# A graph layer and a gated feed-forward net on one core: the last net moved from all 6250 rows to the 3124 chosen ones

## The diff under test

Six things change. (1) The stages `out_1`, `out_1b`, `out_2`, `y_out` and the transposes of `norm_out` leave the "last" pass; the gates move to "old", right behind `norm_out`. (2) `norm_out` writes into a tile `picked` of 513 values per row (normalized row, base, gate), which SP stores to HBM each turn; the base also goes to the output at once. (3) The selection no longer walks over the blocks: from the flags it computes for each of 26 x 128 slots the number of the node that stands there (a table of positions, then 26 small matmuls). (4) A new phase `ffn_of_chosen` gathers the 25 blocks of chosen rows from `picked` by these numbers, runs the net on them in 13 turns, adds and scatters the rows to the output. (5) POOL issues the weights' loads at the start of `merge_ends`, not of the pass. (6) In `merge_ends` the one-hots of all 61 pairs are made in two VectorE instructions ahead, into `qc`, the loop is unrolled, and a few copies in the scans are dropped.

```diff
 def merge_ends(...):
-        one_hot = sb("one_hot", [P, LANES, P])
+        one_hot = keep["qc"][:, 0:MERGES * P].rearrange("p (i n) -> p i n", n=P)
...
+        @block.gpsimd
+        def _(pool):
+            weights.issue(pool)
...
+            def hot(first, last):
+                n = last - first
+                link(v.tensor_tensor(one_hot[:, first:last, :], bc(keep["cols"][:, 0:P].unsqueeze(1), [P, n, P]),
+                                     bc(keep["ecol"][:, first:last].unsqueeze(2), [P, n, P]), ALU.is_equal), "hot")
...
+            for four in fours():
+                places = values_of(nc, "DVE", eregs[0:1, 1, EFIRST + four[0]:EFIRST + four[-1] + 1], BLOCKS * QC)
+                for i, at in zip(four, places):
+                    place = acc[:, bass.ds(at, QC)]
+                    dve.wait_ge(s_summed, i + 1)
+                    if i:
+                        dve.wait_ge(s_added, i)
+                    v.tensor_tensor(place, place, pm[i % LANES][:, 0:QC], ALU.add).then_inc(s_added, 1)
...
-    "last": (("new", "merge"), ("new", "turn_agg"), ("new", "h_b"), ("old", "h_b2"), ("older", "out_1"),
-             ("older", "gate"), ("older", "out_1b"), ("new", "attend"), ("old", "ffn_2"), ("new", "attended"),
-             ("older", "out_2"), ("new", "norm_ff"), ("new", "ffn_1"), ("older", "y_out"), ("old", "ffn_out"),
-             ("old", "norm_out"), ("new", "ffn_1b")),
+    "last": (("new", "merge"), ("new", "turn_agg"), ("new", "h_b"), ("old", "h_b2"), ("new", "attend"),
+             ("old", "ffn_2"), ("new", "attended"), ("new", "norm_ff"), ("new", "ffn_1"), ("old", "ffn_out"),
+             ("old", "norm_out"), ("old", "gate"), ("new", "ffn_1b")),
...
+            def store_picked(turn, final=False):
+                dve_p.wait(sp, turn, "gate_kept", beside=s_zero)
+                sp.dma_start(rows_of(dram["picked"], turn, slice(0, PICKED)), picked[:, lane, :, :])...
+                    sp.dma_start(rows_of(out, turn), picked[:, lane, :, D:2 * D]).then_inc(s_out[lane], 16)
...
 def select_rows(...):
+            g.iota(slot_i[:, :], pattern=[[1, SLOTS * P]], base=0, channel_multiplier=0).then_inc(s_iota, 1)
...
+            dve.wait_ge(s_iota, 3)
...
+            link(v.tensor_scalar(past[:, :], slot_i[:, :], held[:, BLOCKS - 1:BLOCKS], None, ALU.is_ge))
+            link(v.scalar_tensor_tensor(out=owner[:, :], in0=slot_i[:, :], scalar=start[:, 0:1], in1=past[:, :],
+                                        op0=ALU.is_ge, op1=ALU.subtract), "owner")
...
+            for slot in range(SLOTS):
+                mm = t.matmul(found[:, at_:at_ + BLOCKS + 1], owner[:, slot * P:(slot + 1) * P], held[:, :], ...)
...
+def ffn_of_chosen(nc, dram, keep, weights, ids, out):
+    turns = SLOTS // W
+            def gather(i):
+                if i >= AHEAD:
+                    pool.wait_ge(s_y, i - AHEAD + 1)
+                for w in range(widths[i]):
+                    g.indirect_dma_start(rows[:, i % AHEAD, w, :], None, dram["picked"], ...)
+            def scatter(i):
+                pool.wait_ge(s_y, i + 1)
+                for w in range(widths[i]):
+                    g.indirect_dma_start(out, ..., y[0:n, i % 2, w, :], None)
+            for i in range(AHEAD):                     # AHEAD = 3
+                gather(i)
+            for i in range(turns):
+                scatter(i)
+                if i + AHEAD < turns:
+                    gather(i + AHEAD)
...
+            turn(0)                                    # TensorE: four transposes
+            for i in range(turns):
+                hidden(i)                              # 256 -> 1024, ScalarE applies the gelu
+                if i + 1 < turns:
+                    turn(i + 1)
+                if i >= 1:
+                    output(i - 1)                      # 1024 -> 256
+            output(turns - 1)
```

More of the change, by code:

```diff
@@ L983, in merge_ends, with fours @@
         s_rows = [sem(f"rows{i}") for i in range(len(CUTS) - 1)]
[L984 to L987, removed]
+        s_summed = sem("summed")
+        s_added = sem("added")
         count = {"n": 0, "at": {}}
         block = ctx.enter_context(nc.Block())
[L991 to L1002, removed]
+        def fours():
+            for first in range(0, MERGES, LANES):
+                yield range(first, min(first + LANES, MERGES))
         @block.sync
         def _(sp):
+            sp.dma_start(node[:, :], dram["ends"][0:ENDS].partition_broadcast(H)).then_inc(s_node, 16)
             for i in range(len(CUTS) - 1):
@@ L1158, in node_pass @@
+def node_pass(nc, kind, a, dram, keep, weights, out=None):
     weave = WEAVES[kind]
-    layer = 0 if kind != "last" else 1
-    nxt = 0 if kind == "first" else 1
     with Phase(nc) as ctx:
@@ L1399, in _ @@
                 one(later((0, None, 0), b), b)
[L1400 to L1403 removed]
+            for s in (s_picked, s_out) if kind == "last" else (s_hout, s_kvout):
+                landed(sp, s, (0, None, TURNS // 2))
+                landed(sp, s, (1, None, TURNS // 2 - 1))
         @block.gpsimd
         def _(pool):
[L1407 to L1409 removed]
+            if kind == "first":
+                weights.issue(pool)
             nc.gpsimd.memset(power[:, :], -0.5).then_inc(s_power, 1)
@@ L1675, in do @@
                 elif stage == "ffn_2":
-                    if kind == "last" and exists(later(turn, -2)):
-                        dve_p.wait(pe, later(turn, -2), "y_b")
                     output(turn, w_2, "ffn_2", "gelu")
-                elif stage in ("out_1", "out_1b"):
-                    if stage == "out_1":
-                        act_p.wait(pe, turn, "out_x")
-                    for bank in (0, 1) if stage == "out_1" else (2, 3):
-                        banks_free(turn, bank, "out")
-                        hidden(turn, f_1, "out_1", bank)
-                elif stage == "out_2":
-                    if exists(later(turn, 2)):
-                        dve_p.wait(pe, later(turn, 2), "attended")
-                    output(turn, f_2, "out_2", "gelu_out")
-            pe.wait_ge(s_weights, 16 * len(loads))
+            pe.wait_ge(s_weights, 16 * len(weights.loads))
             blocks_of(pe, do)
@@ L1778, in select_and_store @@
         s_prior = sem("prior")
-        s_out = [sem(f"out{i}") for i in range(2)]
+        s_start = sem("start")
+        s_found = sem("found")
         count = {"n": 0, "at": {}}
```

452 lines of the change are left out of this document (289 added, 163 removed).

## What the kernel has to compute

```python
weights = (jnp.einsum('bsd,do->bso', x, wr) + br)[..., 0]     # one gate per node
k  = max(1, int(CAPACITY * s)); kk = k - 1                     # 3125 and 3124
_, idx = jax.lax.top_k(weights, k); sel_idx = idx[:, :kk]
sel = jnp.take_along_axis(x, sel_idx[:, :, None], axis=1)
h = jax.nn.gelu(jnp.einsum('bkd,dh->bkh', sel, w1) + b1)       # 256 -> 1024
y = jnp.einsum('bkh,hd->bkd', h, w2) + b2                      # 1024 -> 256
y = y * w_sel[..., None]
processed = jnp.zeros_like(x).at[batch_idx, sel_idx].set(y)
return processed + x
```

## Baseline

| what | value |
|---|---|
| median of 3 runs | 5206.49 us (5199.6 to 5270.99) |
| the profiled execution's own time | 5177.41 us |
| its span, first to last instruction | 5175.5 us |
| mean granted TensorE clock | 0.907 of full speed |
| busy in the span: PE / DVE / ACT / POOL | 3953.5 / 3264.5 / 1793.7 / 1943.6 us |
| "last" pass, first instruction to the next phase's first | 4231.50 to 5104.88 us |
| selection and store | 5104.88 to 5175.5 us |

### Profiler output for the unedited kernel

The page is one execution under the profiler, slowest core; times in us unless marked ns, Lnnn a source line. Parts: engine busy times, 40 slices in busy tenths (PEclk is TensorE's granted clock), DMA queues, the critical chain, the costliest instruction groups (busy, mean ns, idle before and its releaser), DMA issues. The chain is left out here.

```text
span 5175.5 us, 84744 instructions
## 1 busy us (share of the span) xinstructions
PE 3953.5 (76%) x17828; PEld 2700.2 (52%) x17829; DVE 3264.5 (63%) x7493; ACT 1793.7 (35%) x4909; POOL 1943.6 (38%) x1887
## 2 busy tenths in 40 slices
PE   2775778877878756999967777777778649999994
PEld 1443444444444434777734444444444328888883
DVE  4775777777777754555547776777777654444444
ACT  0112444444444421222224444444444403333331
POOL 2115666666666611000046665565566300000000
PEclk8997899898998877999989998998899869999997
DMA  3225666666656611111146666565566310000001
GB/s 73 87 86 169 174 182 182 179 181 172 187 171 187 173 46 52 57 57 54 53 142 185 179 174 172 170 178 169 168 179 177 113 51 26 24 24 24 24 17 50
DMA packets 347567, 617.38 MB, mean 119 GB/s; under 512 B 106280, under 2 KB 198506, under 8 KB 347338
## 3 DMA queue, kind: packets, MB, share of 16 engines
q0 software_dynamic: 136960, 447.68, 29.7%
q1 hardware_dynamic: 210538, 168.89, 11.4%
HBM read 563.57 MB, written 53.61 MB: 119 GB/s over the span
## 5 line engine op out<-in xcount | busy, mean ns | idle before, releaser
L669 POOL DMA_INDIRECT edge_kv<-kv,edge_idx x1664 | 1794.9, 1079 | 1118.9 <-issue 430.8
L848 PE MATMUL edge_sums<-edge_kv,edge_sel 128*128 128x272 f32 x3328 | 1057.9, 444 | 595.2 <-ACT edge_sums L916 363.3
L848 PEld LDWEIGHTS edge_sums<-edge_kv,edge_sel 128*128 128x128 f32 x3328 | 622.2, 206 | 890.3 <-issue 792.3
L915 ACT COPY acc<-edge_sums x1664 | 643.0, 386 | 1271.3 <-PE edge_sums L848 491.6
L801 PE MATMUL edge_q<-qc,edge_spread 128*128 x3328 | 965.5, 416 | 126.3 <-issue 61.1
L801 PEld LDWEIGHTS edge_q<-qc,edge_spread 128*128 128x128 f32 x3328 | 634.4, 205 | 367.4 <-issue 285.0
L916 ACT COPY edge_sums<-edge_blank 128x272 f32 x1664 | 658.5, 396 | 3.2 <-issue 3.2
L711 DVE TENSOR_TENSOR edge_kv<-edge_kv,edge_q 128x512 f32<-128x512 f32 x832 | 558.4, 671 | 103.4 <-PE edge_q L801 56.9
L760 DVE TENSOR_TENSOR edge_kv<-edge_kv 128x512 f32<-128x512 f32 x832 | 566.8, 681 | 7.9 <-ACT edge_kv L905 7.2
L718 DVE TENSOR_REDUCE edge_score<-edge_kv 128x16 f32<-128x512 f32 x832 | 561.3, 675 | 0.2
L733 DVE TENSOR_TENSOR_SCAN edge_up<-edge_flags,edge_turned 64x128 f32<-64x128 f32 x208 | 85.7, 412 | 443.4 <-PE edge_turned L830 277.4
(11 more groups left out here) (352 smaller groups left out, 4744.2 us busy)
## 6 DMA issues: line engine op xcount, KB each, us to landing
edge_rel<-step_rel SPq DMA_DIRECT2D x208, 256.0 KB
edge_kv<-kv,edge_idx POOLq DMA_INDIRECT x1664
edge_flags<-step_flags SPq DMA_DIRECT2D x416, 32.0 KB
kv<-first_kv_out SPq DMA_DIRECT2D x25, 512.0 KB
kv<-middle_kv_out SPq DMA_DIRECT2D x25, 512.0 KB
end_rows<-edge_ends SPq DMA_DIRECT2D x416, 8.5 KB
h<-first_h SPq DMA_DIRECT2D x25, 256.0 KB
middle_h_in<-h SPq DMA_DIRECT2D x25, 256.0 KB
```

Of the source, the lines that this page charges most:

```text
L669: nc.gpsimd.indirect_dma_start(kv[:, turn[0], j, 0:KV], None, dram["kv"], bass.IndirectOffsetOnAxis(ap=idx[:, turn[0], j:j + 1], axis=0)). ...
L848: pe_p.tick(t.matmul(psa[:, bass.ds(place[j % 2], QC)], sel[:, j, :], kv[:, turn[0], j, D:ROW], start=False, stop=True, skip_group_check=T ...
L915: s.copy(acc[:, bass.ds(at, QC)], psa[:, bass.ds(bank, QC)])
```

## Forecast, written ahead of the run

The last pass was taken as bound by PE, the merges by engine hand-over. Terms -328.5, -25.8, -45, +3, +3 and +227.5 gave -166: 5011 us profiled, 5040 us with 29 added; range 4985 to 5100.

## Measured

The edit saved 3.4% of the run time.

The changed kernel takes 5043.55 us (median; 5031.94 to 5050.65), the kernel before 5204.69 beside it: a ratio of 0.9657, 95% interval 0.960 to 0.9714. The forecast was 5040.

A forecast was written before the change was run, and what follows sets the result against it.

The forecast's parts named there:

- merge loops: Sums in both merges: with one-hots out of the chain, 0.84 us a sum, 51 per loop; -45, ends -69 and -27.
- "last" pass from its first merge: Last pass: matmuls and transposes removed, 848.2 us falls to 519.7; -328.5, ends -340 and -305.
- waits for weights: Starts of middle and last passes: VectorE's waits of 10.03 and 15.79 us vanish with earlier loads; -25.8, at worst 0.
- way into the loops: Ahead of the merge loops: wide one-hots mostly fill idle time, rows' loads share POOL's queue with weights; +3, ends -4 and +26.
- rest of the selection and the net, less the store: Tail: slot computation 21.7, barrier 1.2 and chosen net 236, less the old store's 31.4; +227.5.
- The beat: Last pass: a loop through PE and VectorE, gates included, sets each turn at 20.0 us, ends 19.5 and 21.
- The stall: Chosen net: gathers issued behind scatters leave PE idle 2.9 us in 10 turns, 29 in all.
- The loss of clock: Chosen net: PE slows after each stall, half the 2.04 us lost after 5.56 idle; 10 x 1.0 = 10.
- A lower clock: Rival, last pass and chosen net: PE at clock 0.72 adds 252 us, time 5290; chance 0.05.
- Slower gathers: Rival, chosen net: landing 5.8 and full clock loss cost +28, slower scatters as much; 5065 to 5105; chance 0.10.
- The weights' wait in the merges: Rival, merges: rows share the weights' queue, so 15 to 25 of 25.8 us return; 5055 to 5065; chance 0.06.
- `norm_ff` not hidden: Rival, last pass: VectorE's `attended` and `norm_ff` stick out 2.7 us a turn from `ffn_2`; +65, 5105; chance 0.07.

The follow-up runs named there:

- four_edits: Changed kernel with gathers ahead of scatters, weights' loads behind the merge rows, gates behind a later merge, slot numbers made last; 4946.59 us, ratio 0.9543.
- split_ffn: four_edits plus the last 4 of `ffn_2`'s 16 products moved behind the `norm_ff` transposes in middle and last passes; 4919.49 us, ratio 0.9488.
- gate_later: Changed kernel with the last pass's gates of a turn moved behind the merge of the turn two later; 5038.09 us, executed once.
- stall_doubled: Changed kernel with one more POOL instruction, numbers 0 to 3327, between scatters and gathers of each chosen-net turn; 5059.88 us, ratio 0.9753.
- weights_at_pass: Changed kernel with the weights' loads issued at the start of each pass again; 5050.0 us, executed once.

## Afterwards

### Why the prediction was right

Its mechanism held in the "last" pass, the merge loops and the selection, and in the net but for the clock. On the way into the merge loops it did not: there a rival came true that the sum had left out, and other gains hid it. The number owes something to luck. Term by term, from the two traces:

| term | forecast | measured |
|---|---|---|
| "last" pass from its first merge (848.2 before) | -328.5 | 4750.53 - 4237.32 = 513.2: -335.0 |
| waits for weights | -25.8 | -25.8 |
| merge loops (147.1 before) | -45 | 48.1 + 47.7: -51.3 |
| way into the loops | +3 | merges -39.7 in all, so +11.6 |
| start of the selection | +3 | +2.7 |
| rest of the selection and the net, less the store | +227.5 | 63.5 + 224.1 - 70.6 - 2.7: +214.3 |
| edge passes | 0 | +44.9, scatter |
| sum | -166 | -137 in the traces; -183 without the edge passes and 1.4 of the first pass |

The stages gained 17 us more than forecast. Against that, the edge passes took more in the executions of after that were timed: 5043.55 less the 2023.4 of everything else (the profiled execution's 5039.8 less its 3016.4) is 3020, and 5204.69 less 2205.9 (5177.41 less 2971.5) is 2999. The two errors cancel within 4 us. In the last comparison, where the kernel before ran at 5179.94, the same sum gives 2974 for it, 2975 for four_edits and 2969 for split_ffn: no lasting difference.

*The beat.* The loop was forecast at 20.0 and came at 19.67; 24 turns of 0.33 make 8, a little more than this term's error of 6.5. The order of its parts was right, as gate_later shows: with the gates out of the loop it is TensorE with its waits for ScalarE that sets the beat. The stores cost nothing, as assumed, for no wait of VectorE in the pass names a transfer; but the 0.08 read there is the share of all 16 DMA engines and not SP's, and it is 0.24 now.

*The net.* The stall was forecast at 2.9 in ten turns, 29, and measured 23.8 in all, but out of other pieces: from the end of the output at 4881.15 it is 2.1 until POOL's first issue (2.1 was forecast), four issues of 1.3, not three, since TensorE needs both blocks, to 4888.09, and a landing of 2.57, not 4.0. For the landing the nearer row was the one of 64 KB with idle queues, not the 5.8 of the edge pass; I took a middle where the conditions had pointed to one end. I also misread that row: its 2.95 holds the 0.94 of the issue, so the landing is 2.01, and it was the landing that I set at 4.0. The rule of the Trainium skill that was weighed there (DMA: Bandwidth & Descriptors, "Anatomy of one DMA - SWDGE (gpsimd) path") gives 2.6 for this gather, an estimate from that page, and counted from the end of the issue the trace agrees with its 2.57. For the 64 KB gather the rule has 2.15, and counted in the same way the row's 2.01 is near it, so the row was no reason to set the rule aside.

The loss of clock, 10 us in the forecast, came once: 1.7. Half the cost for half the wait was the wrong shape. After a wait of 2.4 to 2.7 the matmuls lost 1.4 to 1.7 us in 8 cases of 54 and nothing in the others; after one of 5.3 to 5.5 they lost 1.5 to 2.9 every time (stall_doubled). The cold start, 3.5, for which the forecast names no row, was 2.5 in slower matmuls (1.12 and 9.09 us in the first turn) and 1.65 in two waits for ScalarE.

*The merges.* The loop's 0.84 a sum was 0.79. The way in was the term with the largest relative error, +3 against +11.6, and it holds two errors of opposite sign. The step that failed let the weights cost the merges almost nothing, and said that the rows' loads share POOL's queue with them. They don't, SP issues them; but the loads ran at the same time (the 16 DMA engines were busy 0.53 of the 32 us from 4121.5, and 0.18 in the same stretch before), and the rows came late for it. With the weights back in the pass the merges are 17.4 shorter, with the weights behind the rows 16.4. So of the 25.8 won at the passes' starts 16 to 17 came back, which is the rival that had a chance of 0.06; the far end of this term, +26, had it in it. What hid it: in weights_at_pass the loops take 48.1 and 47.5, so the way in is 74.4 in both merges, 5.6 less than the 80.0 before, where the forecast had 3 more. Which of the dropped copies and moved one-hots gave this, no run takes apart; nor does a run show where on their way the two kinds of loads hinder each other.

*The selection.* The rest between the wait and POOL's first gather was forecast at 22.9, with two instructions of 3.6 and 11 for the matmuls; these took 1.95, 3.68 and 11.34, and the whole, 63.5 less 2.7 and less the 39.2 (70.6 - 31.4) that stayed, is 21.6. Three printed sums are off a little: these parts add to 21.5, not 21.7, those of the beat to 19.8, not 19.9, and the net without its stall to 207, not 205 (197 if the loss of clock goes with it).

*The rivals.* A lower clock: no, 1.00 in the pass, 0.99 in the net from 4840 to 4980. It stays a danger of such a net, as the longer waits of stall_doubled showed. Slower gathers: no. The weights' wait in the merges: yes, 16 to 17 of the 15 to 25 named, though not by the queue that was named; the total did not show it, because the loops and the rest of the way in gained more than forecast. `norm_ff` not hidden: no, TensorE's transposes behind `ffn_2` follow it without a wait.

### What to carry to other kernels

Work that only some rows need is worth moving behind the selection as long as gather, net and scatter keep TensorE fed: here 335 us left a pass and 217 came back. In a queue that serves both directions, issue what the next turn waits for ahead of what nobody waits for; that order alone was worth 26 us. A load that is moved to an earlier stage competes with that stage's own loads, so put it behind them, not at the stage's start.

### What the runs showed of the hardware

A gather of 128 rows of 513 values holds POOL 0.95 to 1.1 us, a scatter of 256 about as long, and back to back they come every 1.3 us, so the four issues of a turn take 5.2 us, twice the 2.57 of a landing. Idle times of 2.4 to 2.7 us, one in every 17, mostly left TensorE's clock at full (46 of 54 in six traces; the others cost 1.4 to 1.7 us each); idle times of 5.3 to 5.5 cost 1.5 to 2.9 us each in slower matmuls. On VectorE a comparison of 128x3328 integers with one value per row took 1.95 us, the one with a second tensor beside it 3.68. And the same edge passes took 2970.7 to 3022.5 us in twelve traces, so an effect below 1% is read from its stage, not from the whole time.

While POOL wrote 3328 numbers per partition, one small VectorE instruction was held for the whole of it, 2.84 us for 0.22 (four_edits), though the memsets just ahead of it in after (0.10 and 0.06) were not. split_ffn, with the same edit, has the same 2.84. The Trainium skill (SBUF - State Buffer, "SBUF: two separate sides") says that a GpSimd instruction and a VectorE instruction in a 2-port mode share a pair of ports as an exclusive lock, which the one that starts first holds for its whole instruction. The trace agrees: POOL started at 4705.54, the held instruction at 4705.64, and the two ended within 0.04 us of each other. No run here tests another cause, or shows in which mode the VectorE instruction ran.
